# GpSimd waits for its own gathers, after the fourth and after the seventh of every group, in a graph network kernel

## The chip, the cores and the metric

The kernel runs on one core of a Trainium2 chip, as one launch. The metric is the time of the device in microseconds; before the change it is 12063.18 us, the median of three runs (12058.74 to 12090.95). The matrix engine is called PE here, the vector engine DVE, the scalar engine ACT, GpSimd POOL and the sync engine SP.

## The reference, cut to what matters

A graph has 6250 nodes with 96 channels and 206250 directed edges, sorted by target node. Two networks run one after the other, each followed by a residual sum and a layer norm.

```
# first network: one pass over all edges
message = mlp(concat(x[row], x[col], edge_feat))      # relu, then a normalisation over all edges
agg     = segment_sum(message, col)

# second network: three layers, one pass over all edges each
h       = x @ W                                       # 4 heads of 24 channels
e       = leaky_relu(alpha_s[src] + alpha_d[dst])
ex      = exp(e - segment_max(e, dst)[dst])
out     = segment_sum(h[src] * ex, dst) / segment_sum(ex, dst) + b
x       = relu(out)
```

The parts `x[row]`, `h[src]` and `alpha_s[src]` are gathers: for each of the 206250 edges one row of a table in HBM is fetched by an index.

## The kernel before, in words

The edges are cut into NG = 231 groups of 896 edges, 128 partitions by TPG = 7. A pass over the edges (`edge_block`) therefore has 231 groups, and there are four passes: one for the messages (table `table_m`, 96 floats a row) and one for each of the three attention layers (`table_a`, 101 floats a row). For each group POOL issues seven gathers (line 713), each of which fetches 128 rows, one to a partition, into one of RING = 8 buffers `rows`. Each gather adds 16 to the semaphore `gat` of its buffer when it has landed.

Who waits for whom in a pass:

- POOL (`gather`, lines 705 to 714) waits before a group for `freed`, which says that the buffer of eight groups ago is free, and every eighth group for a block of indices. It adds one to `begun`, which nobody waits for, and issues seven gathers.
- SP (`hand_over`, line 663) waits until all seven gathers of a group have landed and adds 7 to `landed` (line 666). Then it does `release` for the group LAG = 4 back: it waits for `done` and adds one to `freed` (line 674). In this order, one group after the other.
- DVE, ACT and PE work in steps (`take_pairs`), two to a turn of their loop, one step to a group but for one step more in a pass. DVE starts a step when `landed` has come (line 1142 in an attention layer, 822 in the message pass). In the attention layers a step is spread over several turns: DVE masks (1152), PE transposes the masked logits (1257), ACT takes the positive part (1191), DVE the maximum (1131), ACT the exponential (1205), PE transposes it (1249), ACT copies it out (1198), PE multiplies it with the gathered rows (1266), ACT scales the sums (1212), DVE adds them up (1123) and gives `done`. That last one is four steps behind the first. In the message pass `done` comes from line 808, two steps behind.

The gathers of a group are issued back to back, and POOL can be up to four groups ahead of the newest group that the step engines have in hand.

Of the kernel before, what the change touches and what calls it, by code (L numbers as in the profile page):

```python
# [20 lines left out]
TPG = 7  # L21
GE = P * TPG
NG = -(-E // GE)
# [3 lines left out]
RING = 8  # L27
# [54 lines left out]
def gnn_kernel(nc, x, xT, src, dst, edgeT, Wn, bn, gn, betan, We, be, ge, betae,  # L82
               Wm, bm, gm, betam, Wl, WlT, att_src, att_dst, bias, out):
    with ExitStack() as ctx:
# [8 lines left out]
        def sem(name):  # L93
            names.append(name)
            return ctx.enter_context(nc.semaphore(name))
# [548 lines left out]
        def edge_block(quads, at_quads, table, width, with_edges, emit, passes):  # L644
# [2 lines left out]
            s_idx = [emit.sems[f"idx{k}"] for k in range(2)]  # L647
            s_gat = [emit.sems[f"gat{k}"] for k in range(RING)]
            s_edge = [emit.sems[f"edge{k}"] for k in range(RING)]
            landed, begun, done, freed = (emit.sems[n] for n in ("landed", "begun", "done", "freed"))  # L650

            with nc.Block() as block:
                @block.sync
                def _(sp):
# [13 lines left out]
                    def release(g, k):  # L668

                        _, (end,) = nc.values_load_multi_w_load_instructions(  # L670
                            ends[0:1, bass.ds(g, 1)], engines=[sp.engine], min_val=1, max_val=NG * (NWA + 1),
                            skip_runtime_bounds_check_because="every group has one step or more, and no more than the windows")
                        wait_positive(sp, done, end, sp_wanted)
                        sp.sem_inc(freed, 1)  # L674
                        if with_edges:
                            load_edges(g + ERING, k)
# [25 lines left out]

                @block.gpsimd
                def _(pool):
                    def gather(g, k, c):
                        if k % CHUNK == 0:
                            pool.wait_ge(s_idx[k // CHUNK], c * 16 + 16)
                        if not (isinstance(g, int) and g < RING):
                            pool.wait_ge(freed, g - (RING - 1))
                        pool.sem_inc(begun, 1)  # L710
                        for j in range(TPG):
                            at = k % CHUNK * TPG + j
                            pool.indirect_dma_start(rows[:, k % RING, j, 0:width], None, table,  # L713
                                                    bass.IndirectOffsetOnAxis(ap=idx[:, k // CHUNK, at:at + 1], axis=0)).then_inc(s_gat[k % RING], 16)
                    for g in range(2 * CHUNK):
                        gather(g, g, 0)
                    with pool.Fori(1, NG // (2 * CHUNK)) as i:
                        for k in range(2 * CHUNK):
                            gather(i * (2 * CHUNK) + k, k, i)
                    for g in range(NG // (2 * CHUNK) * 2 * CHUNK, NG):  # L720
                        gather(g, g % (2 * CHUNK), g // (2 * CHUNK))
# [43 lines left out]
                    take_pairs(pe, emit.tensor_quads, emit.tensor(pe))  # L765

        shared = {f"{n}{k}": sem(f"{n}{k}") for n in ("gat", "edge") for k in range(RING)}
        shared |= {n: sem(n) for n in ("idx0", "idx1", "landed", "begun", "done", "freed")}
        cleared = [v for n, v in shared.items() if not n.startswith("gat")]
        step_sems = {n: sem(n) for n in (  # L770
            "eq_ready", "low_ready", "win_ready", "eqt_ready", "eqts_ready", "u_ready", "ut_ready", "pre_ready", "v_ready",
# [186 lines left out]
        with nc.Block() as block:  # L958
            @block.vector
            def _(dve):  # L960
# [3 lines left out]
                dve.memset(b_stack[:, NWA:, :], 0.0)  # L964
                dve.memset(acc_m, 0.0)
        edge_block(QUADS_M, AT_M, table_m, D, True, Message, 0)


# [332 lines left out]
        with nc.Fori(0, LAYERS) as l:  # L1301
            with nc.Block() as block:
# [51 lines left out]
                def _(sp):  # L1354
# [3 lines left out]
                    sp.wait_ge(s_ta, 16)  # L1358

            edge_block(QUADS_A, AT_A, table_a, TW, False, Attention, l + 1)  # L1360

            with nc.Block() as block:
# [121 lines left out]
```

## Time and profile before

| what | value |
|---|---|
| median of three runs | 12063.18 us |
| the profiled execution's own time | 11998.32 us |
| its span | 11996.5 us |
| POOL busy | 6572.6 us (55%) |
| PE busy | 6217.3 us (52%) |
| DVE busy | 4679.0 us (39%) |
| ACT busy | 3758.7 us (31%) |
| mean busy share of the DMA engines | 0.1 in most slices |

The profile is of one execution. A busy share is the time in which the engine executed something, over the span; no engine is busy for more than 55% of it, so the time lies in waits, and how they follow each other has to be read from the timeline. The gathers are POOL instructions: their time is what POOL took to issue them, not the time until the rows have landed.

### The profile page before, as it was taken

The page shows a single profiled execution, that of the slowest core. Times are in us where ns is not written, and L with a number is a line of the kernel's source. Part 1 is how long each engine was busy: PE and PEld are TensorE (multiplying, and loading weights), DVE is VectorE, ACT ScalarE, POOL GpSimd, SP SyncE. Part 2 cuts the span into 40 slices and gives each one's busy share as a digit, 9 for nine tenths or more (in the row PEclk, how much of TensorE's full clock was granted, in tenths as well). Part 3 has the DMA queues.
Part 4 walks back from the last instruction along what each step waited for, and adds up shares of the span by engine and source line. Part 5 has one row for each costly group of instructions (what it writes and reads, how often), then busy time and mean ns, then how long its engine had stood idle before and what let it go on. Part 6 is the DMA issues. An engine that isn't in the chain of part 4 may idle for free. (4 is left out here: it accounts for less than half of the span.)

```text
span 11996.5 us, 139564 instructions
## 1 busy us (share of the span) xinstructions
PE 6217.3 (52%) x32264; PEld 5526.6 (46%) x32264; DVE 4679.0 (39%) x12446; ACT 3758.7 (31%) x7463; POOL 6572.6 (55%) x6482
## 2 busy tenths in 40 slices
PE   4677788887834444443463443444445444444445
PEld 2266677776733333333363333333435333333334
DVE  5644444444443333333342333333333333333334
ACT  3521222222213333333332333333332333333332
POOL 0255566665435665555535665555553655556552
PEclk7555555555556666666666667666665666676666
DMA  5111111111111111111112111111111111111111
GB/s 109 36 32 31 31 34 33 34 33 32 26 24 31 32 31 32 31 31 31 32 20 36 31 32 31 31 32 31 32 30 25 32 31 31 31 32 31 32 31 22
DMA packets 338288, 393.31 MB, mean 33 GB/s; under 512 B 225462, under 2 KB 232542, under 8 KB 336054
## 3 DMA queue, kind: packets, MB, share of 16 engines
q0 software_dynamic: 206976, 330.75, 13.7%
q1 hardware_dynamic: 131270, 62.12, 2.8%
q8 instruction: 12, 0.20, 0.0%
q14 instruction: 30, 0.25, 0.0%
HBM read 366.44 MB, written 25.99 MB: 33 GB/s over the span
## 5 line engine op out<-in xcount | busy, mean ns | idle before, releaser
L713 POOL DMA_INDIRECT rows<-table_a,idx x4851 | 4814.6, 993 | 3323.9 <-SPq L674 1775.7
L1266 PE MATMUL ps<-rows,work 128*128 x9744 | 1775.3, 353 | 4144.9 <-ACT work L1198 4096.4
L1266 PEld LDWEIGHTS ps<-rows,work 128*128 128x128 f32 x9744 | 1658.1, 264 | 4294.6 <-issue 4292.3
L713 POOL DMA_INDIRECT rows<-table_m,idx x1617 | 1705.8, 1055 | 1531.9 <-SPq L674 534.4
L1131 DVE CUSTOM_DVE_ANT_0 work<-work,ps 128x896 f32<-128x896 f32 x696 | 757.3, 1088 | 3781.9 <-ACT work L1191 3011.1
L1191 ACT ACTIVATE work<-ps,small 128x896 f32<-128x896 f32 x696 | 697.2, 1002 | 2091.6 <-remote 1834.6
L1249 PE MATMUL ps<-ident,work 128*128 128x128 f32 x4872 | 943.8, 352 | 608.3 <-issue 608.3
L1249 PEld LDWEIGHTS ps<-ident,work 128*128 128x128 f32 x4872 | 800.5, 190 | 665.4 <-issue 665.4
L1212 ACT ACTIVATE work<-ps,select 128x97 f32<-128x97 f32 x1392 | 400.1, 339 | 2220.1 <-remote 1616.2
L935 PE MATMUL ps<-W3s,work 97*128 97x96 f32 x3248 | 967.5, 447 | 52.2 <-ACT work L876 51.8
L944 PE MATMUL ps<-work 128*128 128x97 f32 x3248 | 721.8, 409 | 522.8 <-DVE work L854 413.6
L944 PEld LDWEIGHTS ps<-work 128*128 128x128 f32 x3248 | 691.5, 322 | 575.7 <-issue 534.5
L935 PEld LDWEIGHTS ps<-W3s,work 97*128 97x128 f32 x3248 | 901.2, 327 | 68.5 <-ACT work L876 59.0
L1198 ACT ACTIVATE work<-ps 128x896 f32<-128x896 f32 x696 | 636.8, 915 | 942.8 <-issue 858.3
L1257 PE MATMUL ps<-ident,work 128*128 128x128 f32 x4872 | 837.2, 325 | 96.7 <-issue 62.9
L883 ACT ACTIVATE work<-ps,cols 96x896 f32<-96x896 f32 x232 | 232.8, 1003 | 2005.2 <-remote 993.0
L1123 DVE SCALAR_TENSOR_TENSOR big<-big,small,work 128x97 f32 x1392 | 381.4, 317 | 1147.6 <-ACT work L1212 1119.1
L1152 DVE TENSOR_TENSOR work<-work,rows 128x896 f32<-128x896 f32 x696 | 762.8, 1096 | 99.2
L1257 PEld LDWEIGHTS ps<-ident,work 128*128 128x128 f32 x4872 | 745.4, 174 | 98.2 <-issue 63.4
L1205 ACT ACTIVATE work<-work,small 128x896 f32<-128x896 f32 x696 | 718.6, 1032 | 36.7 <-DVE small L1164 24.2
L845 DVE TENSOR_TENSOR work<-ps,rows 128x384 f32<-128x384 f32 x464 | 230.4, 503 | 606.9 <-remote 495.5
L807 DVE SCALAR_TENSOR_TENSOR big<-ps,within,big 128x97 f32 x232 | 74.1, 319 | 981.3 <-PE ps L944 615.7
(245 smaller groups left out, 7268.2 us busy)
## 6 DMA issues: line engine op xcount, KB each, us to landing
rows<-table_a,idx POOLq DMA_INDIRECT x4851
rows<-table_m,idx POOLq DMA_INDIRECT x1617
edge_parts<-big SPq DMA_DIRECT2D x6, 1617.0 KB, 7.7
big<-edge_parts SPq DMA_DIRECT2D x231, 42.0 KB
work<-edge_parts SPq DMA_DIRECT2D x50, 192.0 KB
table_a<-work SPq DMA_DIRECT2D x3, 2474.5 KB, 22.5
b_dram<-big SPq DMA_DIRECT2D x3, 1176.0 KB, 8.0
big<-b_dram SPq DMA_DIRECT2D x3, 1176.0 KB, 18.5
```

The source lines that it names most:

```text
L713: pool.indirect_dma_start(rows[:, k % RING, j, 0:width], None, table, bass.IndirectOffsetOnAxis(ap=idx[:, k // CHUNK, at:at + 1], axis=0)) ...
L935: pe.matmul(o, ut[:, j, :], W3s[:], start=True, stop=False)
L944: last = pe.matmul(ps[:, 6 + par, 0:MW], eq[:, par, j, :], rr[:, par, j, :], start=(j == 0), stop=(j == TPG - 1))
L1131: dve.tensor_tensor_reduce(out=logit[:, par], in0=logit[:, par], in1=ps[:, 2 * par:2 * par + 2, :].rearrange("p b n -> p (b n)")[:, 0:GE], ...
L1152: dve.tensor_tensor(masked[:, par], pen.unsqueeze(2).broadcast_to([P, TPG, H, WA]), source, ALU.add).then_inc(s["a_ready"], 1)
L1191: nc.scalar.activation(logit[:, par], ps[:, 2 * par:2 * par + 2, :].rearrange("p b n -> p (b n)")[:, 0:GE], ACT.Relu, bias=alone[:, par:pa ...
L1198: nc.scalar.activation(probT[:, par].rearrange("p j n -> p (j n)"), ps[:, 4:6, :].rearrange("p b n -> p (b n)")[:, 0:GE], ACT.Copy).then_i ...
L1205: nc.scalar.activation(prob[:, par].rearrange("p j e -> p (j e)"), logit[:, par], ACT.Exp, bias=shift[:, par:par + 1]).then_inc(s["p_ready ...
L1212: last = nc.scalar.activation(part_sums[:, par, v, :], ps[:, 6 + par, 0:D + 1], ACT.Copy, scale=selects[:, bass.ds(at("table", 3) + WA + v ...
L1249: last = pe.transpose(ps[:, 4 + j // 4, (j % 4) * P:(j % 4 + 1) * P], prob[:, par, j, :], ident[:])
L1257: last = pe.transpose(ps[:, 2 * par + j // 4, (j % 4) * P:(j % 4 + 1) * P], masked[:, par, j].rearrange("p h n -> p (h n)"), ident[:])
L1266: last = pe.matmul(ps[:, 6 + par, 0:D + 1], probT[:, par, j, :], rows_of(at("slot", 3))[:, j, 0:D + 1], start=(j == 0), stop=(j == TPG - 1))
```

## The change

After the fourth gather of a group, and after the seventh, POOL now waits until all gathers that it has begun for this group have landed, and then adds one to a new semaphore `settled`, which nobody waits for. The value waited for is the count of the buffer's semaphore `gat`: what earlier passes left there (`gone`), what earlier turns of the ring left there, and 16 for each gather so far. Nothing else is changed.

```
+                    gone = {n: passes * (16 * TPG * n) if isinstance(passes, int) else pool.snap(passes * (16 * TPG * n))
+                            for n in {len(range(k, NG, RING)) for k in range(RING)}}
+
+                    def settle(k, turn, n):
+                        pool.wait_ge(s_gat[k], gone[len(range(k, NG, RING))] + turn * (16 * TPG) + 16 * n)
+                        pool.sem_inc(settled, 1)
+
                     def gather(g, k, c):
...
                             pool.indirect_dma_start(rows[:, k % RING, j, 0:width], None, table,
                                                     bass.IndirectOffsetOnAxis(ap=idx[:, k // CHUNK, at:at + 1], axis=0)).then_inc(s_gat[k % RING], 16)
+                            if j in (TPG // 2, TPG - 1):
+                                settle(k % RING, 2 * c + k // RING, j + 1)
```

The instructions of POOL at one place, two groups of the loop of an attention layer, before the change (`waits` names the semaphores that an instruction waits for; the small ones that only add to a semaphore are not listed):

```order
L709 REGISTER_ALU
L713 DMA rows<-table_a,idx 128x101 [waits freed]
L713 DMA rows<-table_a,idx 128x101 x6
L709 REGISTER_ALU
L713 DMA rows<-table_a,idx 128x101 [waits freed]
L713 DMA rows<-table_a,idx 128x101 x6
```

And the same place in the changed kernel, where the gather has line 720:

```order
L716 REGISTER_ALU [waits gat0]
L720 DMA rows<-table_a,idx 128x101 [waits freed]
L720 DMA rows<-table_a,idx 128x101 x3
L720 DMA rows<-table_a,idx 128x101 [waits gat1]
L720 DMA rows<-table_a,idx 128x101 x2
L716 REGISTER_ALU [waits gat1]
L720 DMA rows<-table_a,idx 128x101 [waits freed]
L720 DMA rows<-table_a,idx 128x101 x3
L720 DMA rows<-table_a,idx 128x101 [waits gat2]
L720 DMA rows<-table_a,idx 128x101 x2
```

The run of seven gathers is cut into four and three, and the wait for `freed` of the next group stands behind a wait for the last gather of this one. No instruction changed its place, and on the other engines nothing moved.

## Rows read from the trace of the kernel before

**Rows 1.** The page's costliest groups: the gathers, and two that wait.
```profile
L713 POOL DMA_INDIRECT rows<-table_a,idx x4851 | 4814.6, 993 | 3323.9 <-SPq L674 1775.7
L1266 PE MATMUL ps<-rows,work 128*128 x9744 | 1775.3, 353 | 4144.9 <-ACT work L1198 4096.4
L713 POOL DMA_INDIRECT rows<-table_m,idx x1617 | 1705.8, 1055 | 1531.9 <-SPq L674 534.4
```

**Rows 2.** Busy times in windows: the gathers' stretches of the four passes.
```profile
core 0: us, PE busy (x) PEld busy (x) DVE busy (x) ACT busy (x) POOL busy (x), PEclk, DMA share, GB/s
483.00:3240.00 2757.00, 2161.72 (x9885) 1884.64 (x9886) 1174.74 (x2926) 575.27 (x674) 1705.79 (x1617) 0.55 0.15 33
3462.00:6148.00 2686.00, 1079.14 (x6314) 1011.72 (x6314) 928.77 (x2714) 926.50 (x2030) 1603.80 (x1617) 0.68 0.16 31
6314.00:8991.00 2677.00, 1081.62 (x6314) 1015.29 (x6314) 929.35 (x2714) 927.11 (x2032) 1605.60 (x1617) 0.69 0.16 32
9157.00:11833.00 2676.00, 1089.20 (x6311) 1023.13 (x6312) 930.31 (x2714) 927.57 (x2032) 1605.23 (x1617) 0.68 0.16 32
```

**Rows 3.** The timeline, one turn of two groups in attention (start, us, what).
```profile
6021.69 1.42 POOL L713 DMA_INDIRECT rows<-table_a,idx  x1 [4.83 <-SPq L674]
6023.42 0.95 POOL L713 DMA_INDIRECT rows<-table_a,idx  x1 [0.31 <-issue]
...
6024.48 3.30 PE L1266 MATMUL ps<-rows,work 128*128 x14 [12.70 <-ACT work L1198]
...
6027.92 0.57 ACT L1212 ACTIVATE work<-ps,select 128x97 f32<-128x97 f32 x2 [1.75 <-PE ps L1266]
...
6029.07 1.70 PE L1257 MATMUL ps<-ident,work 128*128 128x128 f32 x7
...
6038.43 0.95 POOL L713 DMA_INDIRECT rows<-table_a,idx  x1 [0.30 <-issue]
6039.79 1.01 ACT L1191 ACTIVATE work<-ps,small 128x896 f32<-128x896 f32 x1 [8.54 <-remote]
...
6043.54 0.55 DVE L1123 SCALAR_TENSOR_TENSOR big<-big,small,work 128x97 f32 x2
...
6044.91 1.42 POOL L713 DMA_INDIRECT rows<-table_a,idx  x1 [5.54 <-SPq L674]
```

**Rows 4.** DVE in the timeline, after an attention layer's last gather.
```profile
6153.43 1.09 DVE L1152 TENSOR_TENSOR work<-work,rows 128x896 f32<-128x896 f32 x1
...
6172.74 1.09 DVE L1152 TENSOR_TENSOR work<-work,rows 128x896 f32<-128x896 f32 x1
```

**Rows 5.** DVE in the timeline, after the message pass's last gather.
```profile
3254.02 0.32 DVE L807 SCALAR_TENSOR_TENSOR big<-ps,within,big 128x97 f32 x1 [3.60 <-PE ps L944]
...
3291.35 0.32 DVE L807 SCALAR_TENSOR_TENSOR big<-ps,within,big 128x97 f32 x1 [3.45 <-PE ps L944]
```

**Rows 6.** The timeline at an attention layer's first group.
```profile
3462.19 0.97 POOL L713 DMA_INDIRECT rows<-table_a,idx  x1 [46.37 <-DMA idx<-in_src_dram]
...
3469.72 0.95 POOL L713 DMA_INDIRECT rows<-table_a,idx  x1 [0.30 <-issue]
```

**Rows 7.** SP's line 666, 3470 to 3473 us: duration, first and last start.
```profile
L666 SPq EVENT_SEMAPHORE  x1: 17/17/17, 3472.2 to 3472.2; - x1
```

**Rows 8.** SP's line 674, 6040 to 6045 us.
```profile
L674 SPq EVENT_SEMAPHORE  x1: 17/17/17, 6044.1 to 6044.1; - x1
```

**Rows 9.** Windows of 0.2 us behind the gather of 6038.43.
```profile
core 0: us, POOL busy (x), PEclk, DMA share, GB/s
...
6040.20:6040.40 0.20, 0.00 (x0) 0.50 0.60 129
6040.40:6040.60 0.20, 0.00 (x0) 0.50 0.04 0
6040.60:6040.80 0.20, 0.00 (x0) 0.50 0.00 0
```

**Rows 10.** POOL's line 709, an arithmetic step of its sequencer.
```profile
L709 POOLq ALU_OP  x780: 32/32/45, 648.5 to 11733.1; - x195
```

More of the change, by code:

```diff
@@ L649, in edge_block @@
             s_edge = [emit.sems[f"edge{k}"] for k in range(RING)]
-            landed, begun, done, freed = (emit.sems[n] for n in ("landed", "begun", "done", "freed"))
+            landed, begun, settled, done, freed = (emit.sems[n] for n in ("landed", "begun", "settled", "done", "freed"))
             with nc.Block() as block:
@@ L767, in gnn_kernel @@
         shared = {f"{n}{k}": sem(f"{n}{k}") for n in ("gat", "edge") for k in range(RING)}
-        shared |= {n: sem(n) for n in ("idx0", "idx1", "landed", "begun", "done", "freed")}
+        shared |= {n: sem(n) for n in ("idx0", "idx1", "landed", "begun", "settled", "done", "freed")}
         cleared = [v for n, v in shared.items() if not n.startswith("gat")]
```

## The prediction

> **What bounds the kernel now.** I read four views. The page's groups come first: POOL is the busiest engine, but its gathers have 3323.9 us of idle time before them in attention, mostly ended by SP's line 674, the one that says a buffer is free; and PE's largest group sits idle for 4144.9 us before its products, waiting for ACT [rows 1]. So neither is full. The windows then give the size of a pass: from the first gather to the last it is 2757 us for the messages and 2686, 2677 and 2676 us for the layers [rows 2], which over 231 groups is 11.94, 11.63, 11.59 and 11.58 us a group. POOL needs less: a gather takes 1603.80/1617 = 0.992 us in attention and 1705.79/1617 = 1.055 us in the message pass [rows 2], and the gap to the next is 0.30 us [rows 3]. Seven of them are 7 x 1.292 = 9.04 us, or 7 x 1.355 = 9.49 us. About 2.5 us a group are left, in which POOL waits for a free buffer.
>
> The timeline shows how. POOL issues 14 gathers without a break, from 6021.69 to 6039.38, then waits 5.54 us and starts again at 6044.91, 23.2 us after the start before [rows 3]. What it waits for is DVE's line 1123, which ended at 6044.09. And what held that back is odd: PE's transposes of line 1257 ended at 6030.77, but ACT's line 1191, which needs them and had nothing else to do, began at 6039.79, 0.41 us after POOL's last gather had ended, with 8.54 us of idle time put down to "remote" [rows 3]. Earlier in the same train it was not so: PE's line 1266 ended at 6027.78 and ACT's 1212, which waits for it, began 0.14 us later [rows 3]. I read it so that PE's signals come late once a train of gathers has run for some 7 us. Without gathers the steps are much quicker: after a layer's last gather four of DVE's line 1152 stand 19.31 us apart in sum, 6.4 us a step [rows 4], and in the message pass four steps take 37.33 us, 9.3 us a step [rows 5]. So the steps set the pace today, and they are slow because of the train. That is an argument for the change. The question is what the waits cost POOL.
>
> **What a wait costs.** It has two parts. The landing: the seventh gather of a layer's first group ended at 3469.72 + 0.95 = 3470.67 [rows 6], and SP, which waits for just that landing, got past its wait at 3472.2 [rows 7]. That is 1.53 us. From below it is bounded by the DMA packets: after the gather that ended at 6039.38 they were still busy until about 6040.6 [rows 3, 9], 1.2 us. The restart: SP's line 674 freed POOL at 6044.1 [rows 8] and the next gather began at 6044.91 [rows 3], 0.80 us. From below only the usual gap of 0.30 us bounds it, if POOL had the next gather ready behind its wait; I take 0.80, since it is the same situation, POOL's sequencer held by a semaphore with no gather left in front of it. So a wait costs 1.53 + 0.80 - 0.30 = 2.03 us more than going on.
>
> Behind each wait stand all the later gathers, and behind them SP's hand-over and the steps. Nothing covers it: POOL now has 2.5 us of spare time a group, and the two waits ask 4.06 us.
>
> The sum for a group is 9.04 + 4.06 = 13.10 us in attention and 9.49 + 4.06 = 13.55 us for the messages. The steps need 6.4 and 9.3 us, so they keep up, the wait for `freed` is over before POOL comes to it (the buffer it needs is released by the step four groups behind it, and steps that keep up have done that one long ago), and POOL with its landings becomes the bound.
>
> - Four passes: 231 x (3 x 13.10 + 13.55) = 12208 us, against 2757 + 2686 + 2677 + 2676 = 10796 us: +1412 us.
> - The sequencer's own steps, a semaphore's addition (17 ns, as in rows 7) and an arithmetic step (32 ns) [rows 7, 10], 0.05 us a wait, 2 x 231 x 4 = 1848 waits: +92 us.
> - The end of each pass: today the steps lag when the last gather lands; then they will be up to date, and of the four steps that [rows 4] shows there only the last group's and the one more of a pass are left, two fewer: 3 x 2 x 6.4 + 2 x 9.3 = 57 us: -57 us.
>
> In sum +1447 us on the profiled execution's own time of 11998.3 us, 13445 us. The median of the runs is 65 us above that execution, so I say 13510 us, 12% more than before.
>
> **What the bounds give.** The one size that could be larger is the gather itself. The first after a wait took 1.42 us, not 0.95, each time in attention [rows 3]; the first of a layer, after a wait for indices, took 0.97 [rows 6]. I take the mean of today's gathers for all. If the first after each of the new waits took 1.42, a group would take 2 x 1.42 + 5 x 0.95 + 7 x 0.30 + 4.06 = 13.75 us in attention, 0.65 us more, and with as much in the message pass the time would be 231 x 4 x 0.65 = 600 us higher, 14110 us.
>
> The Trainium skill, page "DMA: Bandwidth & Descriptors", section "Anatomy of one DMA — SWDGE (gpsimd) path", gives a DMA from GpSimd a fixed cost of about 2.0 us from issue to completion plus bytes over 436e3; for 128 rows of 404 bytes an estimate is 2.12 us. The trace has 0.95 + 1.53 = 2.48 us for that [rows 6, 7]. With the page's figure the landing would be 1.17 us instead of 1.53 and the sum 12845 us. The same page's section "Rules for kernel authors" says to issue early and to wait late so that this fixed cost is overlapped, which speaks against the change.
>
> **Rivals.**
>
> 1. *The landing is quicker than 1.53 us*, because with at most four gathers in flight nothing is queued, and stands at the bound of 1.2 us. A wait costs 1.73 us, a group 12.50 and 12.95 us: 231 x 50.45 = 11654 us, +858 + 92 - 57, 12956 us. Against it: the row of 3472.2 us is of the seventh gather in a train with no steps beside it, and the DMA engines were idle between gathers. This is also where the page named above would bring it. 8%.
>
> 2. *The signals of PE stay late.* The pauses of 2.3 us may be too short to let them through, and the train of 14 becomes one of 14 with pauses. Then POOL runs two groups in 26.2 us and still stands idle for the 5.5 us of [rows 3] for a buffer: 15.85 us a group, 231 x 4 x 15.85 = 14645 us against 10796, +3849 us, 15910 us in the median. If half of the groups go so, it is midway to the forecast, 14710 us. For it: the late signal of [rows 3] came only after the train's end. Against: the one 6 us into the train came in time, and a part is now at most 5 us long. 7%.
>
> 3. *Not slower.* The restart is hidden and the landing at its bound: a wait costs 1.2 + 0.3 - 0.3 = 1.2 us, a group 11.44 and 11.89 us, and the steps, freed of the late signals, keep up. 231 x 46.21 = 10675 us, -121 + 92 - 57, 11912 us, and in the median 11977 us, a little faster. It decides below 1.28 us a wait: that is where a group takes 11.6 us. It needs both terms at the lower end, and the restart was 0.80 us in the row that shows one. 3%.
>
> 4. *The change does nothing*: if the waits were over when POOL came to them, 12060 us. POOL's sequencer comes to the wait while the gather is being issued, and the landing is 1.53 us later; only a wrong threshold could do that, and this one counts what earlier passes and turns left. 1%.
>
> **How the numbers follow.** The forecast has 81%, with its own range from 13200 (the terms 0.15 us a wait lower) to 14150 us (every first gather at 1.42 us). To leave out no more than 2 in 10 with the rivals, the range goes from 12950 us, which takes in rival 1, to 14200 us. A measurement of this kernel tells about 0.3% from no change. Faster by more than that: rival 3, 3%. Within it: rival 4 and what lies between rivals 3 and 1, 2%. Slower 95%.
>
> **What the profile after would show.** In the timeline POOL's gathers stand in fours and threes, each followed by 2.3 us of idle time, and never by the 5 us wait for SP's line 674. A pass is about 3030 us from first to last gather in attention and 3140 us for the messages. ACT's line 1191 follows PE's 1257 at once, its idle time put down to "remote" shrinks to little, and DVE's idle time is that of waiting for SP's line 666. POOL's busy time stays near 6570 us. The prediction is wrong if POOL still waits for a free buffer, if its pauses are below 1.6 us, or if the gathers get longer than 1.1 us in the mean.

## The result, and the profile after

The changed kernel takes 13458.67 us, the median of four runs (13456.26 to 13462.54), against 12060.96 us for the kernel before (the three runs named ahead and one more, 12031.86 to 12090.95). The ratio is 1.1159, 95% interval 1.1131 to 1.1187: slower by 11.6%. The forecast was 13510 us, with a range from 12950 to 14200 us.

The execution that was profiled took 13456.26 us. In its page of the profile these are the costliest groups that matter. The gather is line 720 now, and all lines behind the change stand 9 further down than before: DVE's start of a step in attention is 1151, PE's products 1275 and its first transposes 1266, ACT's positive part 1200:

```profile
PE 7050.9 (52%) x32264; PEld 6160.7 (46%) x32264; DVE 4657.8 (35%) x12446; ACT 3722.5 (28%) x7463; POOL 6420.2 (48%) x6482
...
L720 POOL DMA_INDIRECT rows<-table_a,idx x4851 | 4777.8, 985 | 4580.8 <-DMA rows<-table_a,idx 3238.5
...
L720 POOL DMA_INDIRECT rows<-table_m,idx x1617 | 1590.3, 983 | 1964.5 <-DMA rows<-table_m,idx 594.4
L1275 PE MATMUL ps<-rows,work 128*128 x9744 | 1868.5, 366 | 843.3 <-ACT work L1207 837.6
...
L1151 DVE SCALAR_TENSOR_TENSOR work<-dstf,big,select 128x224 f32 x696 | 314.3, 452 | 5063.3 <-SPq L666 5063.0
...
L1200 ACT ACTIVATE work<-ps,small 128x896 f32<-128x896 f32 x696 | 687.2, 987 | 47.9 <-PE ps L1266 47.9
```

Against [rows 1] two waits have changed places. Before, POOL's idle time ended mostly with SP's line 674, a free buffer; now it ends with POOL's own gathers ("DMA rows"). Before, PE's products sat idle for 4144.9 us; now that is 843.3 us, and it is DVE that waits, 5063.3 us in front of its first instruction of a step, for SP's line 666, the one that says a group has landed. The idle time of ACT in front of its positive part is 47.9 us for all 696 of them. The steps are no longer late: they wait for rows. PE works longer than before for the same matmuls, 7050.9 us instead of 6217.3 us, at a lower granted clock (a mean of 0.57 of full speed instead of 0.65); that costs nothing here, since the steps have time to spare and wait for rows. The windows of the four passes, from the first gather to the last, answer to [rows 2]:

```profile
core 0: us, PE busy (x) PEld busy (x) DVE busy (x) ACT busy (x) POOL busy (x), PEclk, DMA share, GB/s
482.00:3557.00 3075.00, 2323.90 (x10106) 1972.20 (x10106) 1201.76 (x2983) 615.62 (x689) 1590.28 (x1617) 0.50 0.14 29
3741.00:6826.00 3085.00, 1335.31 (x6398) 1224.99 (x6398) 930.96 (x2745) 916.99 (x2057) 1592.58 (x1617) 0.59 0.14 27
6979.00:10067.00 3088.00, 1326.82 (x6398) 1216.17 (x6398) 930.98 (x2745) 916.95 (x2057) 1592.60 (x1617) 0.59 0.14 27
10218.00:13306.00 3088.00, 1325.97 (x6398) 1215.92 (x6398) 931.04 (x2745) 917.04 (x2057) 1592.57 (x1617) 0.59 0.14 27
```

That is 13.31 us a group for the messages and 13.35, 13.37 and 13.37 us in the layers, where it was 11.94 and 11.63 to 11.58. The timeline shows a group, as [rows 3] did before (start, us, what, and in brackets the idle time before it and what ended it):

```profile
7004.81 0.45 DVE L1151 SCALAR_TENSOR_TENSOR work<-dstf,big,select 128x224 f32 x1 [10.92 <-SPq L666]
...
7005.37 1.02 POOL L720 DMA_INDIRECT rows<-table_a,idx  x1 [2.33 <-DMA rows<-table_a,idx]
...
7006.69 0.94 POOL L720 DMA_INDIRECT rows<-table_a,idx  x1 [0.30 <-issue]
...
7006.86 1.76 PE L1266 MATMUL ps<-ident,work 128*128 128x128 f32 x7 [11.16 <-DVE work L1161]
...
7009.18 0.94 POOL L720 DMA_INDIRECT rows<-table_a,idx  x1 [0.30 <-issue]
...
7010.45 0.99 ACT L1200 ACTIVATE work<-ps,small 128x896 f32<-128x896 f32 x1
...
7012.52 0.94 POOL L720 DMA_INDIRECT rows<-table_a,idx  x1 [2.39 <-DMA rows<-table_a,idx]
...
7018.43 1.02 POOL L720 DMA_INDIRECT rows<-table_a,idx  x1 [2.48 <-DMA rows<-table_a,idx]
```

Four gathers from 7005.37, a pause of 2.39 us, three from 7012.52, a pause of 2.48 us, and at 7018.43 the next group. 13.06 us for this one. PE is done with its transposes at 7008.62, and ACT takes its positive part from 7010.45, as soon as its exponential (1214) has ended; nothing in this stretch is "remote". The addition to `settled`, which comes when the wait is over, tells the two parts of a pause:

```profile
L710 POOLq EVENT_SEMAPHORE  x1: 17/17/17, 7011.8 to 7011.8; - x1
```

The fourth gather ended at 7009.18 + 0.94 = 7010.12, so the landing took 1.68 us, and the next gather began 0.72 us behind the wait. Over all four passes this is what ended the idle time before a gather, in us and times:

```profile
  DMA rows<-table_a,idx: 3238.5, 1341
  issue: 1512.9, 4628
  SPq L674: 616.9, 241
  DMA rows<-table_m,idx: 594.4, 254
```

1341 + 254 = 1595 pauses, of 2.4 us each, are put down to the landing. The 241 of SP's line 674 are of 2.56 us each, so they are the same pause behind a seventh gather and not a wait for a buffer, which was 5 us; none of them is over 3.1 us. Line 674 only happened to be the later event: POOL needs the buffer of eight groups ago, and SP frees the one of five groups ago at that moment.

### The profile page after: what moved, and what is told of

Read it like the earlier page. It is cut to its first block and busy times, and to the rows that moved or that the text cites. A ratio compares the mean times of both kernels' runs of the same rounds, so it can differ in the third digit from the quotient of the medians.

```text
span 13454.2 us, 141813 instructions
## 1 busy us (share of the span) xinstructions
PE 7050.9 (52%) x32264; PEld 6160.7 (46%) x32264; DVE 4657.8 (35%) x12446; ACT 3722.5 (28%) x7463; POOL 6420.2 (48%) x6482
## 5 line engine op out<-in xcount | busy, mean ns | idle before, releaser
L1258 PE MATMUL ps<-ident,work 128*128 128x128 f32 x4872 | 1215.6, 427 | 4339.8 <-ACT work L1214 4315.1
L1258 PEld LDWEIGHTS ps<-ident,work 128*128 128x128 f32 x4872 | 940.9, 222 | 4477.8 <-issue 2770.4
L720 POOL DMA_INDIRECT rows<-table_m,idx x1617 | 1590.3, 983 | 1964.5 <-DMA rows<-table_m,idx 594.4
L1275 PE MATMUL ps<-rows,work 128*128 x9744 | 1868.5, 366 | 843.3 <-ACT work L1207 837.6
L1275 PEld LDWEIGHTS ps<-rows,work 128*128 128x128 f32 x9744 | 1735.2, 275 | 1037.6 <-issue 1037.6
L1151 DVE SCALAR_TENSOR_TENSOR work<-dstf,big,select 128x224 f32 x696 | 314.3, 452 | 5063.3 <-SPq L666 5063.0
L1266 PE MATMUL ps<-ident,work 128*128 128x128 f32 x4872 | 1173.7, 418 | 133.8 <-DVE work L1161 133.8
L1266 PEld LDWEIGHTS ps<-ident,work 128*128 128x128 f32 x4872 | 1046.7, 229 | 138.5 <-DVE work L1161 138.5
L953 PE MATMUL ps<-work 128*128 128x97 f32 x3248 | 764.9, 425 | 355.9 <-issue 284.9
L831 DVE SCALAR_TENSOR_TENSOR work<-dstf,base_w,select 128x224 f32 x928 | 357.2, 447 | 1031.4 <-SPq L666 1031.4
L1200 ACT ACTIVATE work<-ps,small 128x896 f32<-128x896 f32 x696 | 687.2, 987 | 47.9 <-PE ps L1266 47.9
L919 PE MATMUL ps<-ident,work 128*96 128x128 f32 x1624 | 400.9, 424 | 153.2 <-DVE work L831 153.2
L945 PE MATMUL ps<-work 96*128 96x96 bf16 x1624 | 462.9, 285 | 0.0
```

The costliest lines, as they stand in the source:

```text
L945: last = pe.matmul(o, eqT[:, par, j, :], b_win[:, par], start=False, stop=True)
L953: last = pe.matmul(ps[:, 6 + par, 0:MW], eq[:, par, j, :], rr[:, par, j, :], start=(j == 0), stop=(j == TPG - 1))
L1200: nc.scalar.activation(logit[:, par], ps[:, 2 * par:2 * par + 2, :].rearrange("p b n -> p (b n)")[:, 0:GE], ACT.Relu, bias=alone[:, par:pa ...
L1258: last = pe.transpose(ps[:, 4 + j // 4, (j % 4) * P:(j % 4 + 1) * P], prob[:, par, j, :], ident[:])
L1266: last = pe.transpose(ps[:, 2 * par + j // 4, (j % 4) * P:(j % 4 + 1) * P], masked[:, par, j].rearrange("p h n -> p (h n)"), ident[:])
L1275: last = pe.matmul(ps[:, 6 + par, 0:D + 1], probT[:, par, j, :], rows_of(at("slot", 3))[:, j, 0:D + 1], start=(j == 0), stop=(j == TPG - 1))
```

## The experiments

Each run was taken beside runs of the kernel before on the same chip, and chips differ (11570 to 11910 us for the kernel before here), so ratios are compared first. They have a limit: where POOL's chain sets the pace, the ratio carries the spread of the kernel before, while a gather has a median of 0.94 to 0.95 us in every trace; there the length of a pass is told as well. All edits but one are to the two lines behind the gather in the changed kernel. The lines of the other engines stand 9 further down than in the kernel before, 11 in the kernels with a fill and its wait (ACT's 1209 and 1223 are 1198 and 1212 before, DVE's 1153 and 1163 are 1142 and 1152), and 12 in the one with a fill and no wait for it.

**Three waits a group.** Is POOL's own chain the bound, so that each further wait costs its full price?

```
-                            if j in (TPG // 2, TPG - 1):
+                            if j in (2, 4, TPG - 1):
                                 settle(k % RING, 2 * c + k // RING, j + 1)
```

> POOL now waits after the third, the fifth and the seventh gather of a group. If the time is POOL's own chain (my theory), a third pause of 2.43 us in place of a gap of 0.32 us adds 2.11 us a group: 924 x 2.11 = 1950 us on the changed kernel's 13459 us, 15400 us. If the loss of the change lies instead in something that the waits did once (POOL no longer runs ahead, the steps start late for each group), a third wait adds little: under 14000 us.

Measured: 15271.0 us, 1.2809 of the kernel before (1.2773 to 1.2846). The windows of its message pass and of its first layer:

```profile
483.00:3985.00 3502.00, 2323.77 (x10106) 1973.21 (x10106) 1202.16 (x2983) 615.48 (x689) 1565.42 (x1617) 0.50 0.12 26
4169.00:7721.00 3552.00, 1314.45 (x6398) 1204.81 (x6398) 932.46 (x2745) 917.14 (x2057) 1591.40 (x1617) 0.58 0.12 24
```

A layer's pass grew from 3085 to 3552 us, 2.02 us a group for one wait more. That is the price of a wait that the prediction worked out as 2.03 us, measured by itself. In the message pass it is 1.85 us (3502 against 3075 us), in part because the gathers there got shorter as well, 0.968 us against 0.983. POOL's chain is the bound.

**One wait a group, behind the seventh gather.** If so, a kernel with one of the two waits should be faster than the kernel before.

```
-                            if j in (TPG // 2, TPG - 1):
+                            if j == TPG - 1:
```

> Only the wait behind the seventh gather is kept. POOL's chain is then 7 x 0.985 + 6 x 0.32 + 2.43 = 11.25 us a group, less than the 11.6 us of the kernel before. If POOL's chain and the steps' own pace are all there is, the steps no longer being held up, the time is 924 x 11.25 us against 10796 us, with 57 us off at the ends: about 11550 us, 4% faster than before. If the signals of PE are late again, because a train of seven gathers is longer than the 7 us after which they were late before, the steps set the pace and it is 11900 to 12200 us. If the loss is simply shared by the two waits, half of it is left: 12760 us.

Measured: 11572.49 us, 0.9708 (0.9681 to 0.9736). Faster than the kernel before, as expected; the gain is 3% and not 4%, because the kernel before takes 11909 us on this chip, while the kernel's own time is the one expected, 11550 us, within 0.2%. Its groups:

```profile
L720 POOL DMA_INDIRECT rows<-table_a,idx x4851 | 4775.4, 984 | 3162.9 <-DMA rows<-table_a,idx 1485.2
L1151 DVE SCALAR_TENSOR_TENSOR work<-dstf,big,select 128x224 f32 x696 | 314.4, 452 | 3660.1 <-SPq L666 3651.1
L1200 ACT ACTIVATE work<-ps,small 128x896 f32<-128x896 f32 x696 | 687.0, 987 | 41.8 <-PE ps L1266 41.8
```

A pass is 2613 us in a layer, 11.31 us a group, and the steps wait for rows again. So one pause of 2.5 us in every seven gathers is enough to let PE's signals through, and it costs less than the late signals did.

**One wait a group, behind the fourth gather.**

```
-                            if j in (TPG // 2, TPG - 1):
+                            if j == TPG // 2:
```

> Only the wait behind the fourth gather is kept. By POOL's chain it costs the same as the one behind the seventh, 11.3 us a group, 0.97 of the kernel before. If the loss came from the next group's wait for a free buffer standing behind the wait for the seventh gather, this one would be faster than the wait behind the seventh by more than 1%.

Measured: 11234.07 us, 0.9672 (0.9635 to 0.971). By the ratios that is the same gain. The traces say more; the windows of a layer's pass, first with the wait behind the seventh gather, then with the one behind the fourth:

```profile
6041.00:8654.00 2613.00, 1319.34 (x6398) 1209.23 (x6398) 931.66 (x2745) 916.64 (x2055) 1592.04 (x1617) 0.61 0.16 32
5934.00:8435.00 2501.00, 1342.30 (x6398) 1225.28 (x6398) 931.58 (x2745) 921.25 (x2056) 1537.92 (x1617) 0.60 0.17 34
```

The second is 112 us shorter, 0.48 us a group; the message passes are 2611 and 2617 us. Half of it, 0.25 us, is in the gaps: the pause is a mean of 2.34 us behind the fourth gather and 2.51 us behind the seventh, where the steps that POOL does between two groups stand behind the wait, and the gap behind a group's first gather is 0.30 us and not 0.39. The other half is in the gathers of the layers, a mean of 951 ns against 984 ns:

```profile
L720 POOL DMA_INDIRECT rows<-table_a,idx x4851 | 4611.6, 951 | 2987.2 <-DMA rows<-table_a,idx 1612.2
```

Why is told in the last section. So POOL's chain does not cost the same at both places, as was expected. The two kernels ran on different chips, and no run here has both on one.

**Waits that are over at once.** The same two places, but POOL waits for what has happened long ago. It tells whether the instructions themselves, or a wait as such, do anything.

```
                             if j in (TPG // 2, TPG - 1):
-                                settle(k % RING, 2 * c + k // RING, j + 1)
+                                pool.wait_ge(begun, g + 1)
+                                pool.sem_inc(settled, 1)
```

> The same number of waits and additions on POOL at the same two places, but for a value of begun that POOL itself has already reached, so that nothing has to land. If the landing and the restart are the price, this is the kernel before: 12060 us within 0.3%. If the sequencer's instructions and register steps themselves cost or break up the run of gathers, POOL's pauses show behind every fourth and seventh gather and the time is up to 12500 us.

Measured: 11933.55 us, 1.0021 (0.9994 to 1.0048). No change. Neither the instructions nor a wait that is over costs or brings anything: the 11.6% is in waits that hold POOL up, with their landing and restart, and the 0.05 us a wait that the prediction added for the sequencer's own steps is not seen when POOL has spare time.

**One wait every second group.** Trains of 14 gathers, as before, but a pause behind each.

```
-                            if j in (TPG // 2, TPG - 1):
+                            if j == TPG - 1 and k % 2 == 1:
```

> The wait behind the seventh gather, but only in every second group: one wait for 14 gathers. POOL's chain falls to 6.9 + 1.95 + 1.05 = 10.2 us a group, below what the steps took before. If PE's late signals (from about 7 us into a train) set the pace then, it is 0.98 to 1.00 of the kernel before. If POOL's chain alone decides, it is 0.90.

Measured: 11638.44 us, 1.0028 (1.0002 to 1.0055). The gain of one wait a group is gone. Two rows of its timeline and its group of ACT's positive part show why:

```profile
7014.78 0.58 ACT L1221 ACTIVATE work<-ps,select 128x97 f32<-128x97 f32 x2 [7.65 <-remote]
...
7016.86 1.41 POOL L720 DMA_INDIRECT rows<-table_a,idx  x1 [4.71 <-SPq L674]
```

```profile
L1200 ACT ACTIVATE work<-ps,small 128x896 f32<-128x896 f32 x696 | 697.0, 1001 | 2004.1 <-remote 1287.8
```

ACT stands for 7.65 us with what it needs done by PE, and POOL then waits 4.71 us for a buffer: the picture of [rows 3]. The length of the train is what matters, not that there is a landing now and then.

**The wait behind the next group's first gather.** POOL waits for the landing of the seven gathers of the group before, 1.3 us later than in the kernel with one wait.

```
-                            if j in (TPG // 2, TPG - 1):
-                                settle(k % RING, 2 * c + k // RING, j + 1)
+                            if j == 0 and not (isinstance(g, int) and g == 0):
+                                settle((k - 1) % RING, 2 * c + (k - 1) // RING, TPG)
```

> One wait a group for all seven gathers of the group before, but placed behind the first gather of the next one, so that one gather is in flight over the wait. The landing of 1.53 us is then mostly covered by that gather's 1.27 us: a pause of about 0.3 + 0.8 = 1.1 us, POOL's chain 6.9 + 6 x 0.32 + 1.1 = 9.9 us a group. If it is the landing of what is in flight that lets PE's late signals through, and one gather less in a row is enough, the time could fall to 924 x 9.9 + what lies around = 10300 us. If the signals need POOL and its gathers to be quite still, the steps set the pace as before: 11900 to 12200 us.

Measured: 11616.25 us, 0.9747 (0.9718 to 0.9777), between the two expectations. The stop between the gathers is now short, 1.07 us, and POOL still waits for a buffer:

```profile
7000.16 1.42 POOL L720 DMA_INDIRECT rows<-table_a,idx  x1 [4.30 <-SPq L674]
...
7009.38 0.94 POOL L720 DMA_INDIRECT rows<-table_a,idx  x1 [0.30 <-issue]
7011.40 0.94 POOL L720 DMA_INDIRECT rows<-table_a,idx  x1 [1.07 <-issue]
```

Its ACT groups have 1696.4 us (line 1221) and 773.9 us (line 1200) of idle time put down to "remote". A stop of 1.07 us behind about seven gathers lets a part of the signals through, not all. The theory that any wait between trains suffices falls here.

**POOL's own work in place of the landing.** A stop with nothing to land: POOL fills a tile that holds ones with ones, and waits for that. It separates the landing (1.7 us) from the restart.

```
                             if j in (TPG // 2, TPG - 1):
-                                settle(k % RING, 2 * c + k // RING, j + 1)
+                                pool.memset(ones[:], 1.0).then_inc(settled, 1)
+                                pool.wait_ge(settled, 2 * g + (1 if j < TPG - 1 else 2))
+                                pool.sem_inc(begun, 1)
```

> At the two places of the waits POOL now does a small memset of its own and waits for that, not for the landing. So its sequencer is held up and has to start again, as in the changed kernel, but nothing has to land. By my split of a wait (landing 1.53 us, restart 0.80 us) the pause from gather to gather is the memset of about 0.2 us, 0.3 us before it and the restart: 1.3 us, POOL's chain 6.9 + 5 x 0.32 + 2 x 1.3 = 11.1 us a group. If a short pause is enough for PE's signals the time is near the one wait's, 0.96 of the kernel before. If they come only when everything has landed, the steps set the pace and it is within 2% of the kernel before. If the pauses are 2 us and more, the restart was priced too low and the landing too high.

Measured: 11083.36 us, 0.9543 (0.9506 to 0.958). From its timeline, POOL, and its group of DVE:

```profile
7003.58 0.94 POOL L720 DMA_INDIRECT rows<-table_a,idx  x1 [0.30 <-issue]
7004.51 0.23 POOL L723 MEMSET ones<- 128x128 f32 x1
7005.53 0.95 POOL L720 DMA_INDIRECT rows<-table_a,idx  x1 [0.79 <-issue]
```

```profile
L1153 DVE SCALAR_TENSOR_TENSOR work<-dstf,big,select 128x224 f32 x696 | 314.1, 451 | 3346.6 <-SPq L666 3147.0
```

The fill takes 0.23 us, and 0.79 us behind its end the next gather begins: the restart, with no transfer in it. The landing is the rest of a pause, 2.45 - 0.79 = 1.66 us. DVE waits for rows and next to no signal is late, although the stop is only 1.02 us: of ACT's idle time 24 us are put down to "remote", all in the message pass; in the kernel before it is 4607 us in all. A layer's pass is 2507 us, 10.85 us a group.

**The same once a group, behind the seventh and behind the fourth gather.** POOL's chain would be 9.9 us a group.

```
-                            if j in (TPG // 2, TPG - 1):
-                                settle(k % RING, 2 * c + k // RING, j + 1)
+                            if j == TPG - 1:
+                                pool.memset(ones[:], 1.0).then_inc(settled, 1)
+                                pool.wait_ge(settled, g + 1)
+                                pool.sem_inc(begun, 1)
```

> One short stop of GpSimd per group, behind the seventh gather, with nothing that has to land: a fill of 0.22 us and a wait for it. With the stops of the run before (1.16 us behind the seventh gather), seven gathers of 0.985 us and six gaps of 0.31 us, GpSimd's chain is 9.9 us a group. Theory S (a stop of any length lets TensorE's signals through): 1208 us around the passes + 924 x 9.9 = 10350 us, a ratio of 0.86. Rival T (a train of seven is already longer than the time for which the signals stay prompt, and 1.2 us is too short to let them all out): the steps still set the pace, 11.2 us a group or more, as where GpSimd waits behind the next group's first gather, so 0.95 to 1.00.

> The same short stop once a group, but behind the fourth gather. GpSimd's chain is the same 9.9 us. Theory S: 0.86. Rival T: 0.95 to 1.00. If the place in the group matters only because of where the group's transfers are signalled, the two runs agree within 1%.

 (here with `j == TPG // 2`)

Measured: 11197.61 us, 0.9695 (0.9649 to 0.974), and 11189.47 us, 0.9668 (0.9634 to 0.9702). The first theory, 0.86, falls; with seven gathers in a train the steps set the pace again, 10.8 us a group in a layer (the rival had said 11.2 or more), and POOL waits for a free buffer again, 835.8 us in the first kernel and 867.4 us in the second. The first kernel's timeline:

```profile
7008.26 0.22 POOL L723 MEMSET ones<- 128x128 f32 x1
...
7009.47 0.92 ACT L1209 ACTIVATE work<-ps 128x896 f32<-128x896 f32 x1 [2.94 <-remote]
...
7018.27 0.57 ACT L1223 ACTIVATE work<-ps,select 128x97 f32<-128x97 f32 x2 [5.11 <-remote]
```

Behind trains of seven ACT stands 2.94 and 5.11 us for signals: it goes on 1.21 us behind the end of one train (7008.26), and in the next just at its end (7018.27). So a stop of 1 us is enough behind three or four gathers and not behind seven, where one of 2.5 us is.

**The fill without the wait.** Twice a group, POOL going straight on.

```
                             if j in (TPG // 2, TPG - 1):
-                                settle(k % RING, 2 * c + k // RING, j + 1)
+                                if not (isinstance(g, int) and g == 0 and j < TPG - 1):
+                                    pool.wait_ge(settled, 2 * g + (0 if j < TPG - 1 else 1))
+                                    pool.sem_inc(begun, 1)
+                                pool.memset(ones[:], 1.0).then_inc(settled, 1)
```

> The same fill of 0.22 us on GpSimd, twice a group, but GpSimd goes on behind it without waiting for it (it waits for the fill before it, which ended several us ago). Theory W (what lets TensorE's signals through is that GpSimd's queue runs empty while its sequencer waits): nothing changes but twice 0.2 us of work that lies in GpSimd's wait for a free buffer, so the time of the kernel before, a ratio of 0.99 to 1.01. Rival X (any instruction between the gathers is enough): GpSimd's chain is 7 x 0.985 + 7 x 0.31 + 2 x 0.25 = 9.6 us a group at the least, and the steps are no longer late, so 0.85 to 0.93.

Measured: 11512.37 us, 0.995 (0.9926 to 0.9973).

```profile
7019.54 0.22 POOL L726 MEMSET ones<- 128x128 f32 x1
7021.85 0.57 ACT L1224 ACTIVATE work<-ps,select 128x97 f32<-128x97 f32 x2 [7.62 <-remote]
7023.94 1.42 POOL L720 DMA_INDIRECT rows<-table_a,idx  x1 [4.18 <-SPq L674]
```

Nearly nothing is left of the gain (0.5%, where the fill with its wait brought 4.6%), and the waits of the kernel before are back. Other work between the gathers does not end a train; POOL standing still does.

**A shorter fill.** Does POOL's chain, with everything in its stops, set the pace in the fastest kernel?

```
-                                pool.memset(ones[:], 1.0).then_inc(settled, 1)
+                                pool.memset(ones[:, 0:1], 1.0).then_inc(settled, 1)
```

> As the run with GpSimd's own work twice a group, but the fill writes one column of 128 partitions instead of 128 columns, so it should take less than the 0.22 us measured for the large one. Theory P (GpSimd's chain still sets the pace there, with every stop inside it): each of the 1848 stops is shorter by what the fill is shorter, 0.1 to 0.2 us, so 185 to 370 us less, a ratio of 0.923 to 0.939 where the large fill gave 0.954 [0.951, 0.958]. Rival Q (the pace there is set by the steps, or a shorter stop lets fewer of TensorE's signals through): no gain over the large fill, 0.95 to 0.97.

Measured: 10988.46 us, 0.9477 (0.9444 to 0.9511). That is the fastest of all, between the two expectations, and its interval touches that of the large fill (0.9506 to 0.958), so the ratios alone do not tell the two kernels apart. The traces do: a layer's pass is 2479 us instead of 2507.

```profile
5730.00:8209.00 2479.00, 1338.28 (x6392) 1227.65 (x6393) 931.76 (x2745) 917.01 (x2057) 1704.56 (x2079) 0.60 0.17 34
```

The fill takes 0.12 us and not 0.23, which twice a group would be 0.22 us; 28/231 = 0.12 us came. Most of the rest went into longer gathers, a mean of 1022 ns in the layers against 1010, times seven. In the message pass only 11 us came (2436 us instead of 2447), and there the signals are late again in places, which is the rival's second half (us in sum, times, and the longest):

```profile
ACT work L894 <- remote: 419.4, 47, 12.9
DVE big L818 <- remote: 183.8, 30, 8.0
```

In sum ACT has 487 us of "remote" in that pass, 102 times and up to 12.9 us at once, and DVE 293 us; in the layers neither has any. So for the message pass a stop of 0.9 us is about where it becomes too short.

**Four gathers a group.** The kernel before, without the last three gathers of each group, and SP waits for four. It leaves out three sevenths of the gathered rows (their places hold zeros), so its time is only good for the steps' pace with short trains.

```
-                        for j in range(TPG):
+                        for j in range(FEW):
...
-                        sp.wait_ge(s_gat[k], before[len(range(k, NG, RING))] + turn * (16 * TPG) + 16 * TPG)
+                        sp.wait_ge(s_gat[k], before[len(range(k, NG, RING))] + turn * (16 * FEW) + 16 * FEW)
```

(`FEW` is 4.)

> The kernel before, with only the first four gathers of a group (the last three are left out, their rows keep older data, and SP waits for four). POOL's chain is 4 x 1.29 = 5.2 us a group, so the steps set the pace. At their own pace of 6.4 and 9.3 us a step (read after the last gather of a pass) it takes 231 x (3 x 6.4 + 9.3) = 6583 us for the passes in place of 10796, 7790 us. If a train of eight gathers still makes PE's signals late, more: up to 8 us a step in attention, 8900 us. If the steps' pace has nothing to do with the gathers, the passes stay at 11.6 us a group and the time near 12000 us.

Measured: 7990.97 us, 0.6882 (0.6846 to 0.6917). The windows of its four passes:

```profile
488.00:2563.00 2075.00, 1972.17 (x9860) 1767.15 (x9861) 1159.35 (x2916) 573.09 (x674) 1092.60 (x924) 0.65 0.13 27
2792.00:4346.00 1554.00, 989.92 (x6314) 920.17 (x6314) 922.45 (x2714) 918.36 (x2031) 976.82 (x924) 0.80 0.16 31
4528.00:6086.00 1558.00, 990.14 (x6303) 920.16 (x6304) 923.40 (x2714) 918.17 (x2031) 974.67 (x924) 0.80 0.16 31
6266.00:7833.00 1567.00, 983.30 (x6294) 910.46 (x6295) 923.48 (x2712) 916.90 (x2029) 977.73 (x924) 0.80 0.16 31
```

Over 231 groups that is 8.98 us a group for the messages and 6.73 to 6.78 us in the layers. The prediction had read 9.3 and 6.4 us from what follows a pass's last gather [rows 4, 5]. The same steps that need 11.6 us beside seven gathers a group need 6.8 us beside four. Little of that is PE's clock, although its mean is 0.80 in these windows and 0.68 in [rows 2]: PE's busy time in a layer fell from 1079 to 990 us, 0.4 us a group. POOL issues up to eight gathers in a row here, and ACT still has 701 us of "remote", nearly all in the layers, so these are the steps with few late signals and not quite without.

## Why the prediction was right, point by point

- **What sets the pace before.** That the steps do, because PE's signals are late in a long train, was read from a few rows [rows 3]. It is shown: with a train cut to seven by a pause of 2.5 us the kernel is faster (0.9708), with one of 14 it is not (1.0028), and beside four gathers a group the steps run at 6.8 and 9.0 us. The size of the own pace was off by up to 0.4 us in attention, with no effect, as 13 us was far above either.
- **The price of a wait.** 2.03 us taken, 2.02 us measured by the third wait in a layer. Its parts were 1.53 and 0.80 us; in the group shown they are 1.68 and 0.72 us, so two errors cancel in part. Of the two waits of the change, the one behind the fourth gather costs 2.34 - 0.30 = 2.04 us in the mean of the first layer and the one behind the seventh 2.51 - 0.30 = 2.21 us.
- **The bound after.** POOL with its landings, as forecast; the steps wait for SP's line 666.
- **The sum,** against the windows above:

| term | forecast, us | measured, us |
|---|---|---|
| gathers in the four passes | 231 x 7 x (3 x 0.992 + 1.055) = 6518 | 6368 |
| gaps and pauses in them | 12208 + 92 - 6518 = 5782 | 12336 - 6368 = 5968 |
| around the passes | 11998 - 10796 - 57 = 1145 | 13456 - 12336 = 1120 |
| the profiled execution | 13445 | 13456 |
| what was added for the median | 65 | 2 |

The mechanism was right, and that the sum is right to 0.1% is luck, because errors cancel. The gathers are 150 us less, 116 of them in the message pass, 0.983 us where 1.055 was taken; in the layers the mean hardly moved, 0.992 to 0.985. Gaps and pauses are 186 us more: 5968/924 = 6.46 us a group where 4.06 + 7 x 0.30 + 0.10 = 6.26 were taken. Half of that is in the two pauses, a mean of 2.34 us behind the fourth gather and 2.51 us behind the seventh in the first layer, where 2.38 us was taken for each; the other half is in the five gaps that are left, 1.61 us a group and not 1.50, because the gap behind the first gather of about every tenth group is 1.26 us. Around the passes it is 25 us less. The 65 us added for the median was the step that was off in the end: the runs of the changed kernel lie within 6 us of each other, and the profiled execution was no faster than the rest, while the kernel before spreads over 59 us.

- **The upper end.** That the first gather after each wait might take 1.42 us did not happen, because what lengthens it is not the wait (last section). In the first layer 193 of 231 groups do have one gather over 1.15 us, but it is the second of the group.
- **The rivals.** A quicker landing (rival 1) did not come, 1.68 us instead of 1.2. (Its sum has a slip: 1.2 + 0.80 - 0.30 is 1.70 us a wait and not 1.73, which gives about 12900 us and not 12956.) The late signals (rival 2) were gone: no idle time of ACT or DVE is "remote", and POOL has no 5 us wait left. Rival 3, not slower, needed a wait to cost less than 1.28 us; a stop of that price exists, the 0.72 us (1.02 less the usual gap) of POOL's own fill, and it is in fact faster. Rival 4, that the waits are over when POOL comes to them, is what the idle waits are (1.0021), and the change is not that.
- **The Trainium skill.** Its page "DMA: Bandwidth & Descriptors", section "Anatomy of one DMA — SWDGE (gpsimd) path", by which issue to completion would be an estimate of 2.12 us, is low for this gather: 0.94 + 1.68 = 2.62 us here. The sum by it, 12845 us, was 4.6% low. The section "Rules for kernel authors" (issue early, wait late) holds for two waits a group, ratio 1.1159, and not for one: waiting right behind the seventh gather gives 0.9708.
- **What the profile would show.** Passes of 3030 us in attention and 3140 us for the messages were named; they are 3085 to 3088 and 3075. POOL busy near 6570 us: 6420.2. The rest is as named: fours and threes, ACT behind PE without "remote", DVE waiting for SP's line 666.

## What to carry to other kernels

In this kernel a wait for a transfer cost its whole landing and a restart where POOL had no spare time left (2.02 us for the third wait), and nothing where it had (1.0028 with one wait in two groups): compare its price with the spare time, group by group. An engine that waits in the trace for work that has already ended is a sign that signals are late, and, as here, a short stop of the engine that is busy issuing gathers can be worth more than it costs: two stops of 0.9 us a group in which nothing has to land gave 0.9477, one landing a group 0.97, two landings 1.1159. So the place to test is the number and the length of such stops, not only whether they can be removed.

## What was not expected of the hardware

- **Signals of PE are late during long trains of gathers, and how late depends on train and stop together.** Trains of three or four with stops of 1.0 to 1.2 us: 24 us of ACT's idle time in the whole kernel are "remote". With stops of 0.9 to 1.05 us: none in the layers, 487 us in the message pass. Trains of seven with 2.3 to 2.5 us: 11 us at the most, and with the wait behind the seventh gather 58 us of DVE in the message pass. Trains of seven with stops of 1.0 to 1.2 us: 3412 to 4325 us. Trains of 14: 4607 us before, 3636 us with a landing behind each, 7 to 8.5 us at a time in the rows shown. Other work in the train changes nothing, a wait that is over at once neither. What inside the chip holds the signals stays open; no run here shows it. A wait for all but the newest gather behind every few gathers, which would keep one in flight through the stop, was not tried.
- **A gather that begins beside a certain DVE instruction is longer.** In the kernel with the short fill:

```profile
7008.20 1.09 DVE L1163 TENSOR_TENSOR work<-work,rows 128x896 f32<-128x896 f32 x1
```

```profile
7008.60 1.51 POOL L720 DMA_INDIRECT rows<-table_a,idx  x1 [0.30 <-issue]
```

The DVE instruction masks the gathered rows and reads two tensors in SBUF. The gather began 0.40 us into it and took 0.57 us more than 0.94, nearly the 0.69 us for which the two overlap. In the first layer of the changed kernel all 193 gathers over 1.15 us began inside this instruction. Gathers that began inside other DVE instructions of about the same length did not get longer: over the three layers 411 began inside line 1140, which reads one tensor in SBUF and one in PSUM, and took a mean of 944 ns, where the 621 inside the mask (1161) took 1268 ns. It is also the 1.42 us of [rows 3]: DVE gives `done` and goes straight on to its mask, at 6021.20 us there, and the gather that this frees begins 0.49 us into it. The Trainium skill, page "GPSIMD Engine Reference", section "Specifications", names it: GpSimd's SBUF interface is shared with VectorE, with contention beside DVE instructions that have two SBUF inputs. The trace agrees with the second half, by the rows above; no run here changed the DVE instruction to test it alone.

The overlap explains the shorter gathers of the wait behind the fourth (951 ns). There a gather that begins inside the mask has a mean of 0.12 us of it left, where in the changed kernel it is 0.45 us, and one gather of the first layer is over 1.15 us.

- **GpSimd takes 0.7 to 0.8 us to go on behind a wait** with nothing in front of it, whether a landing (0.72), a buffer (0.80, [rows 3, 8]) or its own fill (0.79) ended it, against 0.30 us between gathers.
